# Taking the first layer's projection out of a two-layer convolution kernel: its matrix folded into the convolution's weights, and the second norm taken from second moments of x

## The chip, the core and the metric

The kernel runs on one core of a Trainium2 chip. TensorE (PE in the rows) multiplies matrices, VectorE (DVE), ScalarE (ACT) and GpSimd (POOL) work element by element, SyncE (SP) issues the transfers. The engines run their own instruction lists in order and meet at semaphores. The metric is the device time of one execution in microseconds, here the median of three runs.

## The reference

The input x is 8 images of 128 channels by 128 x 128 pixels. Two layers follow one another, each a normalisation over 32 groups of 4 channels, a mixing step, and a residual.

```python
def _gn(v, G=32, eps=1e-5):     # mean and variance over a group's 4 channels and all pixels
    ...
# layer 0: linear attention of 4 heads
qkv = jnp.einsum('bchw,oc->bohw', x, w_qkv)
k = jax.nn.softmax(k, axis=-1)                       # over the 16384 pixels
context = jnp.einsum('bhdn,bhen->bhde', k, v)
out = jnp.einsum('bhde,bhdn->bhen', context, q)
y = jnp.einsum('bchw,oc->bohw', out, w_out) + b_out[None, :, None, None]
# layer 1: a 3x3 convolution, 128 channels to 128, zero padding
x = x + _L0_conv_ref(_gn(x), L0_conv_w_qkv, L0_conv_w_out, L0_conv_b_out)
x = x + _L1_conv_ref(_gn(x), L1_conv_weight)
```

Because the context is a 32 x 32 matrix for each head, the whole of layer 0 is one 128 x 128 matrix for each image, applied to every pixel, plus a bias: x1 = A x + b. A depends on the whole image through the softmax, so it is known only after all pixels of the image have been read once.

## The kernel before

**Attention.** An image is 16 blocks of 1024 pixels. For a block, `key` (line 458) multiplies the scaled key weights with the block, `running_max` (L732, VectorE) takes the running maximum, `exp_block` (L579 and L581, ScalarE) the exponential and the factor by which older sums shrink. `turn` transposes a half block of x (L470) and of the exponentials (L477) on TensorE, `evict` (L590, L593, ScalarE) copies both out of PSUM, `gram_product` (L490) multiplies them over the pixels, and `add_gram` (L739, VectorE) adds the result to the sum `gram`.

**The matrix.** After block 15 a chain of small steps alternates between the two engines: `fold` on VectorE (L747 to L764), `chain` on TensorE (L497 to L507). It ends with the matrix `a_full` and the bias.

**Projection.** `project` (L519) loads all 16 blocks of x a second time and multiplies them with `a_full`; ScalarE adds the bias into the whole-image buffer `x1_img` (L607) and sums squares for the second norm (L609). The scale `rstd1` of that norm is ready only after the last block.

**Convolution.** It runs in a Winograd form along the rows: a tile of 16 rows needs 6 units, and an image has 8 tiles, so 48 units. VectorE and GpSimd make the transformed rows (`differences`, `far`, `weigh`, `near`, `outer`, `ends`), ScalarE rounds them to fp32r (`high`, L618), VectorE takes the remainder (`low`, L799). A unit on TensorE is 9 matmuls of 512 columns (L420 to L422): three taps, each high with high, high with low, low with high. ScalarE and VectorE then put the products together into `stage` (L642 to L649, L810 to L841) and SyncE writes it out. The three PSUM banks of `conv_ps` pass from unit to unit.

**Order.** `step_events` writes out one list for all engines; each engine takes its own kinds of event from it, in the list's order. While an image's attention and projection run, the convolution of the image before is spread between them: 2 units beside a block of attention, 1 beside a block of projection. The statistics of the next image (`statistics`, L700, VectorE) are spread in the same way. Image 0 has no convolution beside it and the last image's convolution runs alone.

## Time and profile before

| | us |
|---|---|
| median of 3 runs | 1877.17 (1877.05 to 1879.34) |
| the profiled execution, whole | 1873.21 |
| its span, first to last instruction | 1871.4 |
| TensorE busy in it | 1765.8 (94%) |
| VectorE busy in it | 1433.2 (77%) |
| ScalarE busy in it | 1032.2 (55%) |

The profile is of one execution. A busy time counts an instruction from its start to its end; neighbours on one engine overlap by a little, so the distance between two starts tells what one costs in a row of them. The granted clock is a share of 2.4 GHz, the upper of TensorE's two levels.

### The profile page before, as it was taken

To read this page: it belongs to the slowest core of one execution; us is meant where nothing else is said; L and a number is where in the kernel's file an instruction comes from. 1 tells how busy PE (TensorE), PEld (TensorE's weight loads), DVE (VectorE), ACT (ScalarE), POOL (GpSimd) and SP (SyncE) were. 2 spreads that over 40 slices of the span, in tenths; PEclk is the share of its full clock that TensorE was granted. 3 is DMA by queue.
4 is the path that set the end of the run, shared out by engine and by line. 5 is a ranking of instruction groups with operands and counts; after the bars stand their busy time and mean duration, and the time that the engine had idled before them with its cause. 6 is when DMAs were issued, how large, how long until landed. Compare 5 with 4: busy or idle time off the path is not lost.

```text
span 1871.4 us, 24123 instructions
## 1 busy us (share of the span) xinstructions
PE 1765.8 (94%) x8712; PEld 1311.1 (70%) x8712; DVE 1433.2 (77%) x2027; ACT 1032.2 (55%) x1551; POOL 193.8 (10%) x89
## 2 busy tenths in 40 slices
PE   2997999999999999999999999999999999998886
PEld 1763778667786688767777678766777667775665
DVE  5643878787878787788787888787777877766998
ACT  1648555665547655475555755566553855557222
POOL 1000011101001101110101110110111011011111
PEclk9999999999999999999999999999999999999999
DMA  7556344464436443473444634455343633234111
GB/s 273 165 158 225 102 125 146 159 201 124 147 129 204 151 139 120 147 234 104 146 141 129 236 119 130 135 192 178 114 148 134 202 102 102 87 105 140 63 56 79
DMA packets 65059, 271.05 MB, mean 145 GB/s; under 512 B 7344, under 2 KB 8624, under 8 KB 55728
## 3 DMA queue, kind: packets, MB, share of 16 engines
q1 hardware_dynamic: 63360, 268.46, 43.8%
q8 instruction: 72, 1.18, 0.3%
q10 hardware_dynamic: 1584, 1.05, 0.2%
q14 instruction: 43, 0.35, 0.1%
HBM read 202.38 MB, written 67.11 MB: 144 GB/s over the span
## 4 chain that ended last, share of the span: by engine, by line
PE 65%; issue 15%; DVE 11%; ACT 4%; POOL 3%; DMA 1%; SPq 0%; ACTq 0%; DVEq 0%; POOLq 0%
PE gram_ps L490 12%; PE wide_ps L458 10%; PE conv_ps L420 10%; PE conv_ps L421 10%; PE conv_ps L422 9%; PE wide_ps L470 5%; PE wide_ps L477 5%; PE wide_ps L519 3%; POOL diffs L940 2%; DVE win_lo L799 1%; ACT wide_ps L609 1%; DMA x_img<-in_x 1%; ACT win_hi L618 1%; DVE stage L841 1%; ACT x_img L607 1%
## 5 line engine op out<-in xcount | busy, mean ns | idle before, releaser
L420 PE MATMUL conv_ps<-win_hi,wc_hi 128*128 128x512 f32 x1152 | 520.4, 452 | 26.4 <-DVE far_sum L811 12.1
L421 PE MATMUL conv_ps<-win_lo,wc_hi 128*128 128x512 f32 x1152 | 462.4, 401 | 0.0
L422 PE MATMUL conv_ps<-win_hi,wc_lo 128*128 128x512 f32 x1152 | 460.9, 400 | 0.0
L590 ACT ACTIVATE xt<-wide_ps 128x512 f32<-128x512 f32 x256 | 153.0, 598 | 433.3 <-PE wide_ps L470 433.2
L940 POOL TENSOR_TENSOR diffs<-x_img 128x1024 f32<-128x1024 f32 x64 | 171.8, 2685 | 1308.2 <-ACT near_sb L649 1282.0
L618 ACT ACTIVATE win_hi<-points,rstd 128x1024 fp32r<-128x1024 f32 x192 | 220.8, 1154 | 146.3 <-DVE points L790 42.9
L799 DVE SCALAR_TENSOR_TENSOR win_lo<-points,rstd,win_hi 128x1024 fp32r<-128x1024 f32 x192 | 258.1, 1348 | 40.8 <-ACT win_hi L618 40.8
L420 PEld LDWEIGHTS conv_ps<-win_hi,wc_hi 128*128 128x128 f32 x1152 | 219.5, 191 | 93.5 <-issue 47.3
L490 PE MATMUL gram_ps<-xt,et 128*128 128x129 f32 x2048 | 255.7, 275 | 15.9 <-ACT et L593 8.8
L490 PEld LDWEIGHTS gram_ps<-xt,et 128*128 128x128 f32 x2048 | 248.0, 191 | 30.6 <-ACT xt L590 9.7
L421 PEld LDWEIGHTS conv_ps<-win_lo,wc_hi 128*128 128x128 f32 x1152 | 220.4, 191 | 59.4 <-issue 21.5
L519 PE MATMUL wide_ps<-x_ring,a_full 128*128 128x512 f32 x512 | 246.4, 605 | 12.5 <-ACT wide_ps L609 11.2
L422 PEld LDWEIGHTS conv_ps<-win_hi,wc_lo 128*128 128x128 f32 x1152 | 219.0, 190 | 55.8
L458 PE MATMUL wide_ps<-x_ring,wk_now 128*128 128x512 f32 x512 | 244.6, 601 | 1.4 <-DVE wk_now L724 1.3
L732 DVE TENSOR_SCALAR_CACHE_REDUCE e_block<-wide_ps,neg_max 128x1024 f32<-128x1024 f32 x128 | 164.2, 1282 | 77.0 <-PE wide_ps L458 77.0
L607 ACT ACTIVATE x_img<-wide_ps,x_bias 128x1024 f32<-128x1024 f32 x128 | 142.8, 1116 | 101.9 <-DVE x_bias L764 52.3
L470 PEld LDWEIGHTS wide_ps<-ident,x_ring 128*128 128x128 f32 x1024 | 127.4, 142 | 88.8 <-issue 62.1
L579 ACT ACTIVATE e_block<-wide_ps,neg_max 128x1024 f32<-128x1024 f32 x128 | 143.4, 1121 | 59.2 <-DVE e_block L732 58.8
L519 PEld LDWEIGHTS wide_ps<-x_ring,a_full 128*128 128x128 f32 x512 | 94.1, 191 | 100.9 <-issue 88.5
L700 DVE BATCH_NORM_STATS2 x_stats<-x_pair 128x6 f32<-128x512 f32 x224 | 148.7, 687 | 18.4 <-DMA x_pair<-in_x 18.4
L470 PE MATMUL wide_ps<-ident,x_ring 128*128 128x128 f32 x1024 | 155.8, 275 | 4.7 <-ACT xt L590 4.7
L477 PE MATMUL wide_ps<-ident,e_block 128*128 128x128 f32 x1024 | 155.6, 275 | 3.3 <-ACT e_block L579 3.1
(102 smaller groups left out, 1751.4 us busy)
## 6 DMA issues: line engine op xcount, KB each, us to landing
x_ring<-in_x SPq DMA_DIRECT2D x256, 512.0 KB, 4.0
out<-stage SPq DMA_DIRECT2D x64, 1024.0 KB, 4.8
x_pair<-in_x SPq DMA_DIRECT2D x112, 512.0 KB, 3.5
x_img<-in_x SPq DMA_DIRECT2D x8, 1024.0 KB, 12.9
stage<-in_w_top ACTq DMA_DIRECT2D x1, 192.0 KB, 21.4
stage<-in_w_middle ACTq DMA_DIRECT2D x1, 192.0 KB, 22.7
stage<-in_w_bottom ACTq DMA_DIRECT2D x1, 192.0 KB, 23.9
ident<-in_identity ACTq DMA_DIRECT2D x1, 64.0 KB, 5.3
```

Source lines behind the costliest of these rows:

```text
L420: pe.matmul(ps_out, w_hi, m_hi, start=start, stop=False)
L421: pe.matmul(ps_out, w_hi, m_lo, start=False, stop=False)
L422: return pe.matmul(ps_out, w_lo, m_hi, start=False, stop=stop)
L458: last = pe.matmul(key_ps[:, h * HALF:(h + 1) * HALF], wk_now[:, :], x_ring[:, b % RING, h * HALF:(h + 1) * HALF], start=True, stop=True)
L470: last = pe.transpose(xt_ps[:, s * 128:(s + 1) * 128], x_ring[:, b % RING, h * HALF + s * 128:h * HALF + (s + 1) * 128], ident[:, :])
L477: last = pe.transpose(et_ps[:, s * 128:(s + 1) * 128], e_block[:, b % 2, h * HALF + s * 128:h * HALF + (s + 1) * 128], ident[:, :])
L490: last = pe.matmul(gram_ps[:, 0:GRAM], et[:, h, s, :], xt[:, h, s, :], start=(h == 0 and s == 0), stop=(h == 1 and s == SUB - 1))
L519: pe.matmul(wide_ps[:, 2 * (g % 2) + h, :], a_full[:, :], x_ring[:, r % RING, h * HALF:(h + 1) * HALF], start=True, stop=True).then_inc(pr ...
L618: act.activation(inner(pair_of(win_hi, pair)), pair_of(points, pair), ACT.Identity, scale=rstd1[:, 0:1]).then_inc(win_hi_ready, 1)
L732: dve.tensor_scalar(e_block[:, b % 2, :], key_ps, 1.0, neg_max[:, (b - 1) % 4:(b - 1) % 4 + 1], ALU.mult, ALU.min, accum_out=neg_max[:, b ...
L799: dve.scalar_tensor_tensor(out=inner(pair_of(win_lo, pair)), in0=pair_of(points, pair), scalar=rstd1[:, 0:1], in1=inner(pair_of(win_hi, pa ...
L940: pool.tensor_tensor(diffs[:, 0:4:3], above[:, 0:4:3], below[:, 0:4:3], ALU.subtract).then_inc(outer_ready, 1)
```

## The change

There is no projection any more. The convolution reads x itself (tiles of 18 rows, loaded again into `x_tile`), and its weights are multiplied for each image by the matrix: `compose` on TensorE makes the six units' weights in PSUM, ScalarE and VectorE split them into `wc_hi` and `wc_lo`. What the bias does through the taps is added where a product leaves PSUM (`take_near`, now three ScalarE instructions, and `row_end` at the top and bottom rows).

The second norm needs the mean square of A x + b. It is taken from the second moments of x: for every block ScalarE rounds the transposed x to fp32r (`part_high`, event `split`), VectorE takes the remainder (`part_low`), TensorE multiplies the high part with both (`moment_product`, event `cov`, 8 matmuls of 256 columns into the bank that the gram uses), VectorE adds (`add_moments`). The chain grows from 6 to 9 steps on TensorE: a product of matrix and moments (step 6), the group mean of the squares (7) and nine matrix-vector products for the taps' sums (8).

The attention of all 8 images is now one stream of 128 blocks. The convolution of an image begins two blocks after the image's attention has ended (`LAG`) and runs 3 units beside each block, so the chain of an image lies beside blocks 0, 1 and 2 of the next. Blocks 0 to 17 of the stream have no unit beside them; the last 54 units have no attention beside them. The buffers `xt` and `et` are doubled. The statistics of images 2 to 7 are two ScalarE passes over a block instead of two VectorE instructions.

```diff
+UNITS_PER_BLOCK = 3
+LAG = 2
...
+        first_unit = UNITS_PER_BLOCK * (s - BLOCKS - LAG)
+        def work(n):
+            out.extend(unit_events(first_unit + n) if first_unit >= 0 else [])
+        begins, follows, composes = b == 0 and chained, b == 1 and chained, b == LAG and chained
...
+        out += [("turn", s, 0)]
+        if begins:
+            chain(0)
+        if follows:
+            chain(6)
+        if composes:
+            out.extend(compose_events(p, (0, 1, 2)))
+        out += [("key", s + 1)] if s + 1 < ALL_BLOCKS else []
+        out += [("evict", s, 0)]
+        if composes:
+            out.extend(compose_events(p, (3, 4, 5)))
+        work(0)
+        if begins:
+            chain(1)
+        if follows:
+            chain(7)
+        out += [("cov", s - 1), ("add_cov", s - 1)] if s else []
+        out += [("turn", s, 1)]
+        if begins:
+            chain(2)
+        out += [("max", s + 1)] if s + 1 < ALL_BLOCKS else []
+        out += [("evict", s, 1)]
+        if follows:
+            out.append(("root", p))
         work(1)
-        out += [("key", 1, 0)] if following else []
-        work(1)
-        out += [("max", 1, 0)] if following else []
-        out += [("norm_sum",), ("norm_mean",)]
-        out += [("exp", 1, 0)] if following else []
-        out += [("edge", TILES - 1), ("norm_eps",), ("sum_low", TILES - 1), ("norm_std",), ("sum_high", TILES - 1)]
-        if not conv:
-            out = [e for e in out if e[0] not in CONV_KINDS]
-            out += [("differences", TILES), ("far", TILES), ("weighted", TILES), ("near", TILES), ("outer", TILES),
-                    ("ends", TILES)]
-    if not attend:
-        work(CONV_UNITS)
-        out += [("edge", TILES - 1), ("sum_low", TILES - 1), ("sum_high", TILES - 1)]
+        if begins:
+            chain(3)
+            out += [("exp", s + 1)]
+            work(2)
+            chain(4)
+            out += [("gram", s), ("split", s)]
+            chain(5)
+            out += [("add_gram", s)]
+        else:
+            out += [("gram", s)]
+            out += [("exp", s + 1)] if s + 1 < ALL_BLOCKS else []
+            out += [("split", s)]
+            work(2)
+            if follows:
+                chain(8)
+            out += [("add_gram", s)]
+        out.append(("load", s + RING))
+        if q + 1 < IMAGES:
+            out += [("pivot", q + 1)] if b == 0 and q else []
+            for _ in range(0 if b > 12 else 2 if b % 4 == 3 else 1):
+                j = next(pending, None)
+                if j is not None:
+                    out += [("stat", q + 1, j), ("load_stat", BLOCKS * q + j + 2)]
+            out += {13: [("moments", q + 1), ("mean", q + 1), ("deviation", q + 1)],
+                    14: [("variance", q + 1), ("eps", q + 1), ("scale_key", q + 1)]}.get(b, [])
...
+            def compose(p, u):
+                pe.wait_ge(chain_in, CHAIN * p + CHAIN)
+                if u >= CONV_BANKS:
+                    pe.wait_ge(weights_low, UNITS * p + u - CONV_BANKS + 1)
+                elif p:
+                    pe.wait_ge((near_summed, origin_added, edge_added)[u], TILES * p)
+                bank = conv_ps[:, u % CONV_BANKS, :]
+                if u < WITH_CENTRE:
+                    pe.matmul(bank[:, 0:2 * CH], a_dev[:, :], base[:, u, 0:2 * CH], start=True, stop=True)
+                    last = pe.matmul(bank[:, 2 * CH:3 * CH], a_dev[:, :], wc_made[:, u, :], start=True, stop=True)
+                else:
+                    last = pe.matmul(bank[:, 0:3 * CH], a_dev[:, :], base[:, u, :], start=True, stop=True)
+                last.then_inc(composed, 1)
...
-                if i == 0 and t:
-                    pe.wait_ge(near_summed, tile_of(p, t))
-                elif i == 1 and t:
-                    pe.wait_ge(origin_added, tile_of(p, t))
-                elif i == 2 and t:
-                    pe.wait_ge(edge_added, tile_of(p, t))
...
+            def moment_product(s):
+                q, b = divmod(s, BLOCKS)
+                pe.wait_ge(part_low_ready, s + 1)
+                pe.wait_ge(gram_added, s + 1)
+                if s:
+                    pe.wait_ge(cov_added, s)
+                if b == BLOCKS - 1 and q + 1 < IMAGES:
+                    pe.wait_ge(chain_in, CHAIN * q + 3)
+                elif b == 0 and q:
                     pe.wait_ge(var1_ready, q)
-                pe.wait_ge(gram_added, (BLOCKS + 1) * q + b + 1)
-                for h in range(2):
-                    pe.wait_ge(xt_ready, HALVES * q + 2 * b + h + 1)
-                    pe.wait_ge(et_ready, HALVES * q + 2 * b + h + 1)
-                    for s in range(SUB):
-                        last = pe.matmul(gram_ps[:, 0:GRAM], et[:, h, s, :], xt[:, h, s, :],
-                                         start=(h == 0 and s == 0), stop=(h == 1 and s == SUB - 1))
-                last.then_inc(gram_done, 1)
...
-            def project(q, g):
-                r = BLOCKS + g
-                if g == 0:
-                    pe.wait_ge(chain_in, CHAIN * q + MATRICES + 1)
-                pe.wait_ge(ring_loaded[r % RING], 16 * (2 * BLOCKS // RING * q + r // RING + 1))
-                if g >= 2:
-                    pe.wait_ge(squares_ready, BLOCKS * q + g - 1)
-                for h in range(2):
-                    pe.matmul(wide_ps[:, 2 * (g % 2) + h, :], a_full[:, :], x_ring[:, r % RING, h * HALF:(h + 1) * HALF],
-                              start=True, stop=True).then_inc(proj_done, 1)
...
-                per = BLOCK // WIDTH
-                act.activation(x1_img[:, 1 + per * g:1 + per * (g + 1), :], group_ps.rearrange("c (r w) -> c r w", w=WIDTH),
-                               ACT.Identity, bias=x1_bias[:, 0:1]).then_inc(x1_ready, 1)
-                act.activation(group_ps, group_ps, ACT.Square, bias=x1_bias[:, 0:1],
-                               accum_out=squares[:, g:g + 1]).then_inc(squares_ready, 1)
+            def part_high(s):
+                act.wait_ge(xt_ready, 2 * s + 2)
+                if s >= 2:
+                    act.wait_ge(cov_done, s - 1)
+                act.activation(x_parts[:, s % 2, :, 0, :], xt[:, s % 2, :, 1:GRAM], ACT.Identity).then_inc(part_high_ready, 1)
...
+            def statistics(i, j):
+                n = BLOCKS * (i - 1) + j
+                if j == 0:
+                    act.wait_ge(pivot_ready, i - 1)
+                act.wait_ge(pair_loaded[n % 2], 16 * (n // 2 + 1))
+                act.activation(x_pair[:, n % 2, :], x_pair[:, n % 2, :], ACT.Identity, bias=neg_pivot[:, 0:1],
+                               accum_out=x_sums[:, 0, j:j + 1]).then_inc(stat_summed, 1)
+                act.wait_ge(stat_summed, n - BLOCKS + 1)
+                act.activation(x_pair[:, n % 2, :], x_pair[:, n % 2, :], ACT.Square,
+                               accum_out=x_sums[:, 1, j:j + 1]).then_inc(stat_done, 1)
...
+            def part_low(s):
+                dve.wait_ge(part_high_ready, s + 1)
+                dve.tensor_tensor(x_parts[:, s % 2, :, 1, :], xt[:, s % 2, :, 1:GRAM],
+                                  x_parts[:, s % 2, :, 0, :].bitcast(f32), ALU.subtract).then_inc(part_low_ready, 1)
+            def add_moments(s):
+                dve.wait_ge(cov_done, s + 1)
+                if s % BLOCKS == 0:
+                    dve.tensor_copy(cov[:, :], cov_ps).then_inc(cov_added, 1)
+                else:
+                    dve.wait_ge(cov_added, s)
+                    dve.tensor_tensor(cov[:, :], cov[:, :], cov_ps, ALU.add).then_inc(cov_added, 1)
```

What moves on the engines shows at three places. The names are the program's: `cov` is the sum of moments, `x_parts` the high and low part of x, `chain_in` counts VectorE's chain steps, `gram_added` the finished `add_gram`.

VectorE in one steady block that carries units 0 and 1 of a tile, before:

```order
L739 SCALAR_TENSOR_TENSOR gram<-gram,alpha,gram_ps 128x129 [waits gram_added,alpha_ready,gram_done]
L700 BN_STATS x_stats<-x_pair 128x6 [waits pair_loaded1]
L831 TENSOR_TENSOR stage<-stage,conv_ps 128x4x128 [waits near_summed,unit_done]
L773 TENSOR_TENSOR diffs<-x_img 128x1024 [waits points_ready]
L838 TENSOR_TENSOR stage<-stage,far_sum 128x4x256 [waits edge_added,origin_added,far_summed]
L732 TENSOR_SCALAR e_block,neg_max<-wide_ps,neg_max 128x1024 [waits key_done,max_ready]
L841 SCALAR_TENSOR_TENSOR stage<-far_sum,stage 128x4x256
L799 SCALAR_TENSOR_TENSOR win_lo<-points,rstd,win_hi 128x8x128 [waits win_hi_ready]
L777 SCALAR_TENSOR_TENSOR points<-diffs 128x512 [waits differences_ready]
L779 SCALAR_TENSOR_TENSOR points<-diffs 128x512
L739 SCALAR_TENSOR_TENSOR gram<-gram,alpha,gram_ps 128x129 [waits gram_added,alpha_ready,gram_done]
```

and after, with units 0, 1 and 2:

```order
L1016 TENSOR_TENSOR stage<-stage,far_sum 128x4x256 [waits edge_added,origin_added,far_summed]
L880 TENSOR_TENSOR cov<-cov,gram_ps 128x256 [waits cov_added,cov_done]
L855 TENSOR_SCALAR e_block,neg_max<-wide_ps,neg_max 128x1024 [waits key_done,max_ready]
L1019 SCALAR_TENSOR_TENSOR stage<-far_sum,stage 128x4x256
L974 TENSOR_TENSOR win_lo<-points,win_hi 128x8x128 [waits win_hi_ready]
L952 SCALAR_TENSOR_TENSOR points<-diffs 128x512 [waits differences_ready]
L954 SCALAR_TENSOR_TENSOR points<-diffs 128x512
L871 TENSOR_TENSOR x_parts<-xt,x_parts 128x8x128 [waits part_high_ready]
L984 TENSOR_TENSOR far_sum<-far_sb,conv_ps 128x4x128 [waits out_made,far_taken,unit_done]
L985 SCALAR_TENSOR_TENSOR far_sum<-conv_ps,far_sb 128x4x128
L959 SCALAR_TENSOR_TENSOR weighted<-x_tile 128x1024
L866 SCALAR_TENSOR_TENSOR gram<-gram,alpha,gram_ps 128x129 [waits gram_added,alpha_ready,gram_done]
```

Between two sums of the gram there are now two more instructions, L880 and L871, each behind a wait for another engine, and the sum itself (L866) stands behind both and behind a third unit's work.

TensorE at the image's end, where the next image's norm is worked out, before:

```order
L421 MATMUL conv_ps<-win_lo,wc_hi 128x512
L422 MATMUL conv_ps<-win_hi,wc_lo 128x512
L523 MATMUL gram_ps<-moments,gmat 128x1 [waits moments_ready]
L519 MATMUL wide_ps<-x_ring,a_full 128x512 [waits squares_ready,ring_loaded1]
L519 MATMUL wide_ps<-x_ring,a_full 128x512
L523 MATMUL gram_ps<-var_in,gmat 128x1 [waits var_in_ready]
L519 MATMUL wide_ps<-x_ring,a_full 128x512 [waits squares_ready,ring_loaded2]
L519 MATMUL wide_ps<-x_ring,a_full 128x512
```

and after, at the end of block 14:

```order
L468 MATMUL conv_ps<-win_lo,wc_hi 128x512
L469 MATMUL conv_ps<-win_hi,wc_lo 128x512
L579 MATMUL gram_ps<-var_in,gmat 128x1 [waits gram_added,var_in_ready]
L529 MATMUL wide_ps<-ident,x_ring 128x128 [waits xt_ready]
L529 MATMUL wide_ps<-ident,x_ring 128x128 x3
L536 MATMUL wide_ps<-ident,e_block 128x128 [waits et_ready,exp_ready]
L536 MATMUL wide_ps<-ident,e_block 128x128 x3
L520 MATMUL wide_ps<-x_ring,wk_now 128x512 [waits ring_loaded0,exp_ready,wk_ready]
L520 MATMUL wide_ps<-x_ring,wk_now 128x512
```

The small product with `var_in` waited for VectorE's statistics alone and stood between projections; now it waits for `gram_added` of the same block too, and the next block stands behind it. The product with `moments` stands in the same way at the end of block 13.

TensorE in the chain, before:

```order
L421 MATMUL conv_ps<-win_lo,wc_hi 128x512
L422 MATMUL conv_ps<-win_hi,wc_lo 128x512
L519 MATMUL wide_ps<-x_ring,a_full 128x512 [waits ring_loaded0,chain_in]
L519 MATMUL wide_ps<-x_ring,a_full 128x512
L505 MATMUL gram_ps<-means,a_full 128x2 [waits chain_in]
L519 MATMUL wide_ps<-x_ring,a_full 128x512 [waits ring_loaded1]
L519 MATMUL wide_ps<-x_ring,a_full 128x512
L507 MATMUL gram_ps<-x_means,gmat 128x1 [waits chain_in]
L420 MATMUL conv_ps<-win_hi,wc_hi 128x512 [waits far_summed,win_lo_ready]
```

and after, in block 0 of the next image:

```order
L468 MATMUL conv_ps<-win_lo,wc_hi 128x512
L469 MATMUL conv_ps<-win_hi,wc_lo 128x512
L595 MATMUL gram_ps<-ident,a_full 128x128 [waits chain_in]
L596 MATMUL gram_ps<-means,a_full 128x2
L553 MATMUL gram_ps<-xt,et 128x129 [waits xt_ready,chain_in,et_ready,cov_added,gram_added]
L553 MATMUL gram_ps<-xt,et 128x129 x3
L553 MATMUL gram_ps<-xt,et 128x129 [waits et_ready,xt_ready]
L553 MATMUL gram_ps<-xt,et 128x129 x3
L579 MATMUL gram_ps<-x_means,gmat 128x1 [waits chain_in]
L529 MATMUL wide_ps<-ident,x_ring 128x128 [waits xt_ready]
```

The gram product L553 of block 0 now waits for a chain step of VectorE (`chain_in`), where before a projection and a unit followed the chain's products.

## Rows read from the trace of the kernel before

**Rows 1.** The page, part 1: busy us, share of the span, instructions.

```profile
PE 1765.8 (94%) x8712; PEld 1311.1 (70%) x8712; DVE 1433.2 (77%) x2027; ACT 1032.2 (55%) x1551; POOL 193.8 (10%) x89
```

**Rows 2.** Timeline, one steady attention block: start us, us, engine, line, operation, shape, count.

```profile
910.57 0.60 PE L470 MATMUL wide_ps<-ident,x_ring 128*128 128x128 f32 x4
...
911.45 1.88 PE L458 MATMUL wide_ps<-x_ring,wk_now 128*128 128x512 f32 x4
...
913.16 0.60 PE L470 MATMUL wide_ps<-ident,x_ring 128*128 128x128 f32 x4
...
913.65 1.28 DVE L732 TENSOR_SCALAR_CACHE_REDUCE e_block<-wide_ps,neg_max 128x1024 f32<-128x1024 f32 x1
...
914.85 1.22 DVE L841 SCALAR_TENSOR_TENSOR stage<-far_sum,stage 128x1024 f32<-128x1024 f32 x1
...
914.97 1.12 ACT L579 ACTIVATE e_block<-wide_ps,neg_max 128x1024 f32<-128x1024 f32 x1
...
915.99 0.29 ACT L581 ACTIVATE alpha<-neg_max 128x1 f32<-128x1 f32 x1
...
916.16 1.95 PE L490 MATMUL gram_ps<-xt,et 128*128 128x129 f32 x16
...
918.39 0.35 DVE L739 SCALAR_TENSOR_TENSOR gram<-gram,alpha,gram_ps 128x129 f32<-128x129 f32 x1
...
920.08 0.60 PE L470 MATMUL wide_ps<-ident,x_ring 128*128 128x128 f32 x4
```

**Rows 3.** Timeline, two convolution matmuls of one unit, one after the other.

```profile
1500.94 0.40 PE L422 MATMUL conv_ps<-win_hi,wc_lo 128*128 128x512 f32 x1
...
1501.18 0.40 PE L420 MATMUL conv_ps<-win_hi,wc_hi 128*128 128x512 f32 x1
```

**Rows 4.** Three attention blocks: span, busy PE, PEld, DVE, ACT, POOL (x), clock, DMA, GB/s.

```profile
1551.90:1580.40 28.50, 28.50 (x163) 22.77 (x162) 20.29 (x27) 15.10 (x24) 2.38 (x1) 1.00 0.29 93
```

**Rows 5.** Groups by line and shape: busy us, mean ns of one, idle before.

```profile
L618 ACT ACTIVATE win_hi<-points,rstd 128x1024 fp32r<-128x1024 f32 x192 | 220.8, 1154 | 146.3 <-DVE points L790 42.9 <-PE conv_ps L422 34.8 <-DVE points L779 34.2
...
L810 DVE TENSOR_TENSOR far_sum<-far_sb,conv_ps 128x512 f32<-128x512 f32 x64 | 43.8, 684 | 19.6 <-PE conv_ps L422 18.1 <-issue 1.3
```

**Rows 6.** Timeline of image 0: three ScalarE exponentials, and its first convolution matmul.

```profile
45.80 1.12 ACT L579 ACTIVATE e_block<-wide_ps,neg_max 128x1024 f32<-128x1024 f32 x1
...
117.71 1.12 ACT L579 ACTIVATE e_block<-wide_ps,neg_max 128x1024 f32<-128x1024 f32 x1
...
123.20 1.12 ACT L579 ACTIVATE e_block<-wide_ps,neg_max 128x1024 f32<-128x1024 f32 x1
...
189.10 0.80 PE L420 MATMUL conv_ps<-win_hi,wc_hi 128*128 128x512 f32 x1 [0.64 <-DVE win_lo L799]
```

**Rows 7.** Timeline, from the last gram sum to TensorE's first chain step.

```profile
128.93 0.35 DVE L739 SCALAR_TENSOR_TENSOR gram<-gram,alpha,gram_ps 128x129 f32<-128x129 f32 x1 [3.35 <-PE gram_ps L490]
...
129.86 0.33 PE L497 MATMUL gram_ps<-ident,gram 128*128 128x128 f32 x1 [0.97 <-DVE gram L748]
```

**Rows 8.** Timeline, VectorE's scaled key weights of two images in succession.

```profile
394.72 2.37 DVE L724 TENSOR_SCALAR wk_now<-wk_raw,rstd 128x128 f32<-128x128 f32 x1 [0.67 <-POOL rstd L955]
...
615.22 2.36 DVE L724 TENSOR_SCALAR wk_now<-wk_raw,rstd 128x128 f32<-128x128 f32 x1 [0.67 <-POOL rstd L955]
```

**Rows 9.** The last image alone: its first matmul, and one tile's busy time.

```profile
1731.04 0.79 PE L420 MATMUL conv_ps<-win_hi,wc_hi 128*128 128x512 f32 x1 [5.54 <-DVE win_lo L799]
...
1767.00:1784.00 17.00, 14.12 (x53) 10.66 (x52) 16.90 (x18) 4.43 (x7) 2.67 (x1) 0.90 0.15 62
```

**Rows 10.** A TensorE wait, and the clock granted in the stretch behind it.

```profile
187.13 1.33 PE L490 MATMUL gram_ps<-xt,et 128*128 128x129 f32 x8 [4.52 <-ACT et L593]
...
190.00:194.00 4.00, 4.00 (x13) 3.14 (x13) 1.59 (x3) 3.12 (x4) 0.00 (x0) 0.50 0.00 0
```

**Rows 11.** Timeline, a VectorE operation beside GpSimd's.

```profile
1739.87 2.99 POOL L940 TENSOR_TENSOR diffs<-x_img 128x1024 f32<-128x1024 f32 x1 [12.20 <-ACT near_sb L649]
...
1740.51 2.90 DVE L789 TENSOR_TENSOR points<-weighted 128x512 f32<-128x512 f32 x1
```

1019 lines of the change are left out of this document (531 added, 488 removed).

## The prediction

> **What bounds the kernel now.** The page shows TensorE busy for 94% of the span [rows 1]. Whether it is truly full is read from one steady stretch: in the timeline one attention block of 9.50 us passes on TensorE without a gap, turn 0.88, key 1.71, turn, unit, gram 1.71, unit, until the next turn at 920.08 [rows 2]. One convolution matmul follows the other after 0.235 us [rows 3], so a unit of 9 costs 2.12; with 1.71 for a projection of the key's shape, a projection block costs 3.83. Sixteen of each are 213.3 us. The period from image to image is 220.50 [rows 8]: TensorE waits only 7 us per image. Image 0 alone runs at 5.49 us per block (117.71 to 123.20), and its first unit starts at 189.10 [rows 6]. The last image starts at 1731.04 [rows 9] and takes 140 us; there VectorE is busy 16.90 of 17 us, TensorE 14.12 [rows 9]. So the middle is bound by TensorE's sum, the end by VectorE.
>
> **The steady block.** Removed are projections of 16 x 1.71 = 27.4 us of TensorE per image. Added per block are one more unit's share (the 48 units now lie in 16 blocks, three each) and 8 moment matmuls. The trace has no fp32r matmul of 256 columns. The nearest rows are the gram's records, 1.71/16 = 0.107 each with two passes over 129 columns [rows 2], and the convolution's 0.235 for 512 columns [rows 3]; I take half of the latter, 0.118, since it is the same kind at half the width: 8 x 0.118 = 0.94 per block, between 0.86 and, if width did not count, 1.88. The block becomes 9.50 + 2.12 + 0.94 = 12.56 us and 16 of them 201.0. By the sums alone that is 12.3 us per image less than 213.3.
>
> The Trainium skill, page "TensorE: Matmul & The Clock Gate", section "Back-to-back issue gap", gives 262 cycles of the warm clock for 256 columns, an estimate of 0.109 us per matmul. By it the block would be 12.49, and the whole about 8 us less than forecast.
>
> Can the others keep up? VectorE has 20.29 busy us in three attention blocks without statistics [rows 4], that is one tile plus three times maximum (1.20) and gram sum (0.35) [rows 2]: 15.6 for the tile. Two new blocks hold a tile, two maxima and gram sums (3.1), two `part_low` (a 128x1024 operation, 1.2 like the 1.22 of its neighbours [rows 2]) and two moment sums (128x256 from PSUM, about 0.46 between 0.35 for 129 and 0.68 for 512 columns [rows 2, 5]): 22.0 of 25.1 us. ScalarE trades 2.2 us of projection for 1.15 of `split` [rows 5] and, in images 1 to 6, some 2.5 of statistics per block, and stays near 80%. So TensorE should stay full in the steady blocks, but not by much.
>
> **What the order costs.** With the block's start at 0, TensorE's moments end at 5.65. VectorE adds them (6.2), takes the maximum (7.5) and unit B's share; ScalarE is free after the second half's copies and one more instruction, exponential from 8.6, factor to 9.9 (1.0 and 0.3 [rows 2]), `split` to 11.05; `part_low` to 12.3, then the third unit's 2.4 to 3.0, then the gram sum: it ends at 15.1 to 15.6, 2.5 to 3.0 us into the next block. In the steady state nobody needs it before the next moments at 4.7. But whatever stands on TensorE between two blocks and waits for it stops everything behind it.
>
> *Next image's norm.* The product with `moments` at the end of block 13 waits for the gram sum (15.6) and four small operations (0.8): a wait of 3.9. At the end of block 14 the product with `var_in` waits 2.6, and the key behind it 0.8 for the root and the scaled weights. With 0.6 for the products: 8 us per image. Before, neither waited for a gram sum.
>
> *Block 0.* From the gram sum's start to the chain's first product 0.93 pass [rows 7], so it starts at 3.6 where the turn ended at 0.9: 2.75 waited. Steps 1 to 3 find their inputs nearly in time (0.5). Step 4 waits 1.2, since VectorE must finish unit B's 3.5 (914.85 to 918.39 [rows 2]) before its fold. The gram waits for the fold behind unit C's share: 2.75. With 1.8 of products: 9.0. *Block 1:* waits of 1.0 for the gram sum and the norm's root, 0.5 of products, 2.0 for nine matrix-vector products (18 records at 0.107): 3.5. *Block 2:* composing six units of 384 fp32 columns costs 3.9 (the key's 1.71 for 1024 columns), and the fourth waits 1.8 until VectorE, behind the last tile's sums, has split the first: 5.7. Together 18.2 us per image where the whole chain now costs part of 7.
>
> The period is 201.0 + 18.2 + 8 = 227.2, against 220.5.
>
> **The two ends.** The start to the second exponential at 45.80 [rows 6] stays. Then each block of image 0 runs round a loop: exponential 1.0, factor 0.3, `split` 1.15, `part_low` 1.2, gram sum 0.35, moments 0.94, their sum 0.45, maximum 1.3, with three passages of some 0.15: 7.1 in place of 5.49. Fifteen of these end at 152; VectorE's weight preparation (5.8), double statistics (3.7), the first tile (9.5) and the next image's norm (8) stand in the loop, 179. Blocks 16 and 17 with a chain and no units cost 14 and 12.5, the composing 7.5: first unit at 213.5, 24 later than 189.1. Six periods lead to 1577; 14 blocks of the last attention (173) to 1750; the last tile of image 6 with a chain between VectorE-bound units, then steps 6 to 8, root and composing, 38: 1788; the last image 139, unchanged in what VectorE does: **1927**. With the 1.8 us outside the span as before, 1929 for a profiled execution against 1873.21; the median stands 4 above that run, so **1933 us**, 3% slower.
>
> **The rivals.**
> *TensorE's sum decides (faster).* If the gram sum came before the block's end (VectorE a few microseconds earlier: exponential at 6 rather than 8.6), the waits of 9.4 in the chain and 7.3 at the norm would go and the period be 210.5. Six periods save 100 us: 1833. For it speaks that the attention blocks before pass without any gap; against it, that VectorE, ScalarE and VectorE must follow one another inside one block. Point of decision: a gram sum that ends before 12.6.
> *The loop does not fit.* If VectorE loses more, the same loop sets the steady block. One VectorE operation beside GpSimd's took 2.90 [rows 11] where operations of 512 columns take 0.68 [rows 5]. Such a loss of 2.2 per tile, 22.0 + 2.2, with 0.6 per block of waiting for `split`, is 25.4 for two blocks and stretches along the chain to about 13.1: 110 x 0.5 = 55 more, 1988.
> *Width does not count for the moments.* At 0.235 each the block is 13.5, and image 0's loop 8.0: 1933 + 110 x 0.94 + 15 = 2050.
>
> The clock: behind a wait of 4.52 us it stood at 0.50, the lower level of 1.2 GHz, for the 4 us from 190 to 194 [rows 10], which cost about half of those. The waits of 3.9 come near. The skill's same page, section "HAM oscillation", says that idle gaps between bursts put TensorE back to half rate. By that rule, one drop of 2 us per image, or two, makes 1947 to 1960; the sum goes without it and the range takes it in.
>
> **How the numbers follow.** Forecast as walked (1885 to 1965): 0.62. Loop: 0.15. Width: 0.04. TensorE's sum or most of the way to it: 0.19, of which 0.16 below the before and 0.03 level with it. A walk that finds the waits right but too long reaches down to 1870. A measurement here can tell about 0.2%, 1873.4 to 1880.9. Faster 0.17, the same 0.04, slower 0.79. The range from 1868 to 1998 takes in the forecast and the loop and leaves most of TensorE's sum and the width out.
>
> **What would show it.** In the profile after: distance from turn to turn near 12.56 in steady blocks with no TensorE wait; waits of TensorE on the gram sum at the ends of blocks 13 and 14 and on VectorE's folds in block 0, summing to some 17 us per image; a period of 227; the first unit near 213; image 0 at 7.1 per block; a last image of about 139. A gram sum that ends inside its block, or moments longer than 1.1 per block, would make it wrong.

## The result, and where the time went

The changed kernel takes 1924.74 us (median of four runs, 1922.41 to 1932.04) against 1877.11 for the kernel before in the same runs: 1.0264 times, interval 1.0229 to 1.0298. Forecast were 1933 us, inside a range of 1868 to 1998. The profiled execution took 1923.43 us, its span is 1921.6.

Page of the changed kernel, part 1, to be read beside [rows 1]:

```profile
PE 1754.2 (91%) x9552; PEld 1416.6 (74%) x9552; DVE 1515.0 (79%) x2231; ACT 1111.8 (58%) x1881; POOL 203.7 (11%) x93
```

TensorE is busy for 11.6 us less than before although the span is 50.2 us longer; VectorE for 82 us more. Where the 50 us lie:

| us | before | forecast | after |
|---|---|---|---|
| start to the first unit | 189.1 | 213.5 | 209.0 |
| first unit to the last image's first unit | 1541.9 | 1574.5 | 1584.8 |
| last image alone | 140.4 | 139 | 127.8 |
| span | 1871.4 | 1927 | 1921.6 |

The two borders, timeline of the changed kernel:

```profile
209.01 0.48 PE L467 MATMUL conv_ps<-win_hi,wc_hi 128*128 128x512 f32 x1
...
1793.78 0.47 PE L467 MATMUL conv_ps<-win_hi,wc_hi 128*128 128x512 f32 x1
```

**The steady block.** Timeline of one steady block, from turn to turn, with its moments and two gram sums of VectorE; below it the busy time in two such blocks (columns as in [rows 4]):

```profile
931.67 0.60 PE L529 MATMUL wide_ps<-ident,x_ring 128*128 128x128 f32 x4
...
932.54 1.88 PE L520 MATMUL wide_ps<-x_ring,wk_now 128*128 128x512 f32 x4
...
934.80 0.34 DVE L866 SCALAR_TENSOR_TENSOR gram<-gram,alpha,gram_ps 128x129 f32<-128x129 f32 x1
...
936.38 1.11 PE L574 MATMUL gram_ps<-x_parts 128*128 128x256 f32 x8
...
937.32 0.60 PE L529 MATMUL wide_ps<-ident,x_ring 128*128 128x128 f32 x4
...
944.24 0.60 PE L529 MATMUL wide_ps<-ident,x_ring 128*128 128x128 f32 x4
...
946.25 0.34 DVE L866 SCALAR_TENSOR_TENSOR gram<-gram,alpha,gram_ps 128x129 f32<-128x129 f32 x1
```

```profile
936.00:961.12 25.12, 25.12 (x144) 20.56 (x143) 22.55 (x31) 18.71 (x33) 3.27 (x2) 1.00 0.54 187
```

From turn to turn pass 12.57 us (12.56 forecast), TensorE has no gap, and the clock stands at 1.00. Eight moments take 937.32 - 936.38 = 0.94. The gram sum ends 3.5 us into its next block, or 2.4 in the other parity (946.59 - 944.24). In images 1 to 6 ten distances in a row from key to key are 12.53 to 12.58. Sixteen such blocks would be 201 us, 19.5 under the period of before.

**The image's boundary.** The period from image to image, by VectorE's scaled key weights, is 228.8 to 230.4, on average 229.4 (before 220.5, forecast 227.2): 28.4 us above sixteen steady blocks. These weights for two images in succession:

```profile
1065.72 0.29 DVE L846 TENSOR_SCALAR wk_now<-wk_raw,rstd 128x128 f32<-128x128 f32 x1 [0.66 <-POOL rstd L1072]
...
1294.75 0.29 DVE L846 TENSOR_SCALAR wk_now<-wk_raw,rstd 128x128 f32<-128x128 f32 x1 [0.66 <-POOL rstd L1072]
```

TensorE at the ends of blocks 13 and 14, and the clock behind the first wait:

```profile
812.99 0.40 PE L469 MATMUL conv_ps<-win_hi,wc_lo 128*128 128x512 f32 x1
...
816.25 0.59 PE L579 MATMUL gram_ps<-moments,gmat 128*128 128x1 f32 x2 [2.86 <-DVE moments L825]
...
818.44 3.62 PE L520 MATMUL wide_ps<-x_ring,wk_now 128*128 128x512 f32 x4
...
824.37 1.12 PE L574 MATMUL gram_ps<-x_parts 128*128 128x256 f32 x8
...
834.50 0.35 PE L579 MATMUL gram_ps<-var_in,gmat 128*128 128x1 f32 x2 [2.11 <-DVE gram L866]
...
836.05 3.48 PE L520 MATMUL wide_ps<-x_ring,wk_now 128*128 128x512 f32 x4 [0.27 <-DVE wk_now L846]
```

```profile
816.00:818.00 2.00, 1.75 (x8) 1.75 (x9) 1.22 (x8) 0.09 (x1) 0.00 (x0) 0.50 0.81 205
...
820.00:822.00 2.00, 2.00 (x4) 0.82 (x3) 0.41 (x1) 0.23 (x1) 0.00 (x0) 0.50 0.63 249
822.00:824.00 2.00, 2.00 (x9) 1.59 (x8) 0.00 (x0) 0.00 (x0) 0.00 (x0) 0.81 0.00 0
```

The two products wait 2.86 and 2.11 us, as forecast behind VectorE's late work. What the forecast's sum did not hold: behind the first wait the clock stands at 0.50, the 1.2 GHz level, until about 823 (compare [rows 10]). From the key to the moments pass 824.37 - 818.44 = 5.93 us, in the steady block above 936.38 - 932.54 = 3.84. The same follows behind the second wait (0.57 from 836 to 840). The image shown is the one that loses most here: from the last unit of block 13 to the first turn of block 0, images 1 to 6 lose 7.5 to 11.2 us over two steady blocks, on average 9.2.

TensorE in block 0, and the fourth composing in block 2:

```profile
852.29 0.33 PE L587 MATMUL gram_ps<-ident,gram 128*128 128x128 f32 x1 [1.72 <-DVE gram L890]
...
857.15 1.19 PE L574 MATMUL gram_ps<-x_parts 128*128 128x256 f32 x8 [0.48 <-DVE chain_sb L894]
...
864.76 0.33 PE L595 MATMUL gram_ps<-ident,a_full 128*128 128x128 f32 x1 [0.85 <-DVE a_full L898]
...
867.76 3.78 PE L553 MATMUL gram_ps<-xt,et 128*128 128x129 f32 x16 [2.55 <-issue]
...
894.37 0.67 PE L481 MATMUL conv_ps<-base,a_dev 128*128 128x256 f32 x2 [1.42 <-DVE wc_lo L1037]
```

Chain step 0 waits 1.72 us, the moments behind step 1 0.48, step 4 0.85, the gram 2.55 and the composing 1.42. The gram's row names no releaser ("issue"); an order of the chain tried below names one. Its sixteen matmuls start at 867.76 and the next product at 871.33: 3.57 us in place of 1.71, again at the lower clock (0.51 from 867 to 874).

**The two ends.** In the plain blocks of image 0, exponentials follow each other after 6.75 us (timeline, ScalarE):

```profile
59.12 1.11 ACT L665 ACTIVATE e_block<-wide_ps,neg_max 128x1024 f32<-128x1024 f32 x1
...
65.87 1.11 ACT L665 ACTIVATE e_block<-wide_ps,neg_max 128x1024 f32<-128x1024 f32 x1
```

In the last image a tile takes 15.5 us, before 17.57. GpSimd's operation and VectorE's remainder beside it, and a stretch as in [rows 9]:

```profile
1818.06 4.74 POOL L1083 TENSOR_TENSOR diffs<-x_tile 128x1024 f32<-128x1024 f32 x1 [13.94 <-ACT near_sb L711]
1818.12 1.22 DVE L974 TENSOR_TENSOR win_lo<-points,win_hi 128x1024 fp32r<-128x1024 f32 x1
```

```profile
1827.00:1844.00 17.00, 14.90 (x58) 11.54 (x57) 16.90 (x20) 5.18 (x9) 4.72 (x1) 0.90 0.44 171
```

VectorE is as full as before (16.90 of 17), but GpSimd's operation is now the one that is stretched, to 4.74 us, and the remainder takes 1.22. In the kernel before the same pair reads:

```profile
1774.24 2.67 POOL L940 TENSOR_TENSOR diffs<-x_img 128x1024 f32<-128x1024 f32 x1 [14.91 <-ACT near_sb L649]
...
1774.59 3.41 DVE L799 SCALAR_TENSOR_TENSOR win_lo<-points,rstd,win_hi 128x1024 fp32r<-128x1024 f32 x1
```

### The profile page after: what moved, and what is told of

Read it like the earlier page. It is cut to its first block and busy times, and to the rows that moved or that the text cites. A ratio compares the mean times of both kernels' runs of the same rounds, so it can differ in the third digit from the quotient of the medians.

```text
span 1921.6 us, 26665 instructions
## 1 busy us (share of the span) xinstructions
PE 1754.2 (91%) x9552; PEld 1416.6 (74%) x9552; DVE 1515.0 (79%) x2231; ACT 1111.8 (58%) x1881; POOL 203.7 (11%) x93
## 5 line engine op out<-in xcount | busy, mean ns | idle before, releaser
L1083 POOL TENSOR_TENSOR diffs<-x_tile 128x1024 f32<-128x1024 f32 x64 | 189.2, 2956 | 1121.0 <-ACT near_sb L711 1112.9
L553 PE MATMUL gram_ps<-xt,et 128*128 128x129 f32 x2048 | 264.4, 283 | 22.7 <-issue 22.5
L553 PEld LDWEIGHTS gram_ps<-xt,et 128*128 128x128 f32 x2048 | 258.4, 198 | 35.8 <-issue 25.8
L705 ACT ACTIVATE win_hi<-points 128x1024 fp32r<-128x1024 f32 x192 | 204.1, 1063 | 138.8 <-DVE points L954 76.0
L871 DVE TENSOR_TENSOR x_parts<-xt,x_parts 128x1024 fp32r<-128x1024 f32 x128 | 156.3, 1221 | 152.5 <-ACT x_parts L687 152.5
L520 PE MATMUL wide_ps<-x_ring,wk_now 128*128 128x512 f32 x512 | 257.8, 628 | 1.5 <-DVE wk_now L846 1.5
L974 DVE TENSOR_TENSOR win_lo<-points,win_hi 128x1024 fp32r<-128x1024 f32 x192 | 238.8, 1245 | 0.0
L574 PEld LDWEIGHTS gram_ps<-x_parts 128*128 128x128 f32 x1024 | 137.9, 190 | 32.5 <-DVE x_parts L871 12.6
L574 PE MATMUL gram_ps<-x_parts 128*128 128x256 f32 x1024 | 145.9, 285 | 9.1 <-DVE chain_sb L894 3.3
L681 ACT ACTIVATE et<-wide_ps 128x512 f32<-128x512 f32 x256 | 151.7, 593 | 2.4 <-PE wide_ps L536 2.4
L880 DVE TENSOR_TENSOR cov<-cov,gram_ps 128x256 f32<-128x256 f32 x120 | 50.3, 419 | 126.5 <-PE gram_ps L574 125.5
## 6 DMA issues: line engine op xcount, KB each, us to landing
x_tile<-in_x SPq DMA_DIRECT2D x4, 512.0 KB, 12.6
```

The lines of the kernel that those rows point to most:

```text
L520: last = pe.matmul(key_ps[:, h * HALF:(h + 1) * HALF], wk_now[:, :], x_ring[:, s % RING, h * HALF:(h + 1) * HALF], start=True, stop=True)
L553: last = pe.matmul(gram_ps[:, 0:GRAM], et[:, s % 2, h, i, :], xt[:, s % 2, SUB * h + i, :], start=(h == 0 and i == 0), stop=(h == 1 and i ...
L574: last = pe.matmul(cov_ps, x_parts[:, s % 2, i, 0, :], x_parts[:, s % 2, i, :, :].rearrange("n k c -> n (k c)"), start=(i == 0), stop=(i = ...
L705: act.activation(inner(pair_of(win_hi, pair)), pair_of(points, pair), ACT.Identity).then_inc(win_hi_ready, 1)
L974: dve.tensor_tensor(inner(pair_of(win_lo, pair)), pair_of(points, pair), inner(pair_of(win_hi, pair)).bitcast(f32), ALU.subtract).then_inc ...
L1083: pool.tensor_tensor(diffs[:, 0:4:3], above[:, 0:4:3], below[:, 0:4:3], ALU.subtract).then_inc(outer_ready, 1)
```

## The experiments

The theory: the steady block is what TensorE's sum makes it, and the loss lies where a single TensorE step at an image's boundary stands behind VectorE's queue, with the lower clock behind the longer waits. The rivals are named with each run. Each edit is shown against the changed kernel, or against the kernel of the run that it builds on.

**The norm's products moved inside their blocks.**

```diff
         out += [("cov", s - 1), ("add_cov", s - 1)] if s else []
+        out += [("moments", q + 1)] if norm and b == 13 else []
         out += [("turn", s, 1)]
+        out += {13: [("mean", q + 1)], 14: [("variance", q + 1)]}.get(b, []) if norm else []
...
-            out += {13: [("moments", q + 1), ("mean", q + 1), ("deviation", q + 1)],
-                    14: [("variance", q + 1), ("eps", q + 1), ("scale_key", q + 1)]}.get(b, [])
```

> The two products of the next image's norm move from the ends of blocks 13 and 14 to the place behind the second turn, between the moments and the gram of the same block; VectorE does its part ahead of the second unit's share. Theory (the products wait because they stand behind VectorE's queue at a block's end): in the changed kernel TensorE loses 36.3 - 25.1 = 11.2 us per image there, 5.1 of it waiting, 0.7 products, the rest at the lower clock. The waits of 2.86 and 2.11 us should shrink below 0.6, the granted clock stay at 1.00 through blocks 13 and 14, the period fall from 229.4 to 219 or 220, and the time by 7 x 10 to about 1855 us, below the kernel before. Rival (VectorE's queue as a whole is too long, so that the wait only moves to the gram of block 13 or to the first step of the chain): the sum of waits per image stays, and the time stays between 1905 and 1925.

Measured: 1868.82 us, 0.9958 of the kernel before (0.9941 to 0.9975), 56 us under the changed kernel. The two products:

```profile
787.18 0.38 PE L582 MATMUL gram_ps<-moments,gmat 128*128 128x1 f32 x2 [0.44 <-DVE moments L828]
...
800.08 0.28 PE L582 MATMUL gram_ps<-var_in,gmat 128*128 128x1 f32 x2
```

One waits 0.44 us, the other not at all, and the period is 220.1 to 220.2: 9.2 us per image went, where the theory said 10. It falls short of 70 in sum because of that, because the boundaries of images 0 and 1 gained only 4.6 and 7.8, and because the stretch behind the last norm is 2.8 longer. The 11.2 us that the theory started from are those of the image that loses most, not the average of 9.2.

**The same waits, filled.**

```diff
                     elif what == "mean":
+                        again(BLOCKS * (at[0] - 1) + 14, 24)
...
                     elif what == "variance":
+                        again(BLOCKS * (at[0] - 1) + 15, 20)
```

`again` repeats transposes of the next block's first turn, as many as its second argument says.

> Nothing is moved. Ahead of the two norm products TensorE repeats transposes of the next turn, 24 before the first and 20 before the second, at 0.109 us each: 2.6 and 2.2 us of work that nobody needs, in the time in which it waits 2.86 and 2.11 us anyway. Theory (the lower clock behind the two waits comes from TensorE's idle time): the granted clock stays at 1.00 behind both products, the key there takes 1.71 us in place of 2.6, the period falls by about 4.9 us to 224.5, the time by 7 x 4.9 to about 1890 us. Rival (the clock falls there for another reason, or the time at the lower clock is hidden by VectorE): period and time stay, 1920 to 1930 us.

Measured: 1900.88 us, a period of 225.3 (226.4 for the first of five). TensorE behind the filled wait, and the clock:

```profile
808.25 0.38 PE L586 MATMUL gram_ps<-moments,gmat 128*128 128x1 f32 x2 [0.24 <-DVE moments L834]
...
809.40 1.88 PE L520 MATMUL wide_ps<-x_ring,wk_now 128*128 128x512 f32 x4
```

```profile
808.00:810.00 2.00, 1.76 (x13) 1.52 (x13) 1.42 (x9) 0.76 (x2) 0.00 (x0) 1.00 0.90 248
```

The products are no earlier, but the clock stays at 1.00, and from the key to the moments (at 813.23) pass 3.83 us, as in a steady block. Work that nobody needs shortens the kernel by 24 us, 4.1 us in a period. About 3.2 of these lie across the ends of blocks 13 to 15; the other 0.9 lie in block 0, where no edit was made and the clock stood at 0.50 for half as long as in the changed kernel.

**The gram sum ahead of the third unit's share.**

```diff
+            out += [("add_gram", s)]
             out += [("split", s)]
             work(2)
...
-            out += [("add_gram", s)]
```

> On VectorE the gram sum of a block is moved ahead of the remainder for the moments and of the third unit's share (not in block 0 of an image). It then ends at about 11.4 us of a block of 12.56, inside its block. Theory A (the late gram sum itself is the wait, as the prediction put it): the wait of 2.11 us at the product with var_in goes, the first chain step's 1.72 too, about 4 us of waiting and 2 of lower clock per image, the time falls by some 40 us to 1885. Theory B (everything that VectorE does at a block's end is late, the gram sum is only its last entry): behind the product come VectorE's small addition, GpSimd's root and the scaled key weights, which stay behind the third unit's share; the wait moves to the key (about 2.4 us), the chain's first step still waits for the scaling of the gram; the time stays within 8 us of 1924.

Measured: 1909.79 us. The wait at the product with `var_in` went, and the key waits in its place; two images in succession, and the clock in both behind the wait for the moments, now 2.93 us (2.86 before):

```profile
600.71 3.10 PE L520 MATMUL wide_ps<-x_ring,wk_now 128*128 128x512 f32 x4 [1.97 <-DVE wk_now L847]
...
827.00 1.98 PE L520 MATMUL wide_ps<-x_ring,wk_now 128*128 128x512 f32 x4 [1.99 <-DVE wk_now L847]
```

```profile
581.00:583.00 2.00, 1.29 (x6) 1.29 (x7) 1.15 (x11) 0.00 (x0) 0.00 (x0) 0.50 0.53 87
...
810.00:812.00 2.00, 1.03 (x9) 1.03 (x10) 1.35 (x11) 0.03 (x1) 0.00 (x0) 1.00 0.44 87
```

Theory B is right on the waits: the key waits 1.97 to 1.99 us, step 0 of the chain 1.83. The gram sum as such was not the cause; VectorE's queue at a block's end was. The time still fell by 15 us, for a reason neither had foreseen. In every second image the same wait of 2.93 us leaves the clock at 1.00, and there three distances from key to key, across the ends of blocks 13 to 15, sum to 45.7 us in place of 50.3. In the changed kernel they average 48.9 over six images, here 48.0: that is 6 of the 13 us between the two spans. Another 3.3 lie ahead of the first unit (205.67 for 209.01), and some 3 in block 0, where the clock stood at 0.50 for a shorter time in five of seven images.

**The chain.** First the two output sums, which go beside the next image's units.

```diff
-        out += [("row_end", t), ("edge", t), ("sum_low", t), ("sum_high", t)] if last else []
+        out += [("row_end", t), ("edge", t)] if last else []
```

> The two last output sums of an image (1.22 us each on VectorE) leave the end of its last tile, where they stand ahead of the split of the new weights, and go beside the first two units of the next image, as at every other tile. Theory (the fourth composing waits for VectorE, which is behind with those sums): the wait of 1.42 us at the fourth composing falls below 0.4, block 2 becomes shorter by about 1.2 us, the time by 7 x 1.2 to about 1915 us. Rival (the wait is for ScalarE's rounding of the new weights, which VectorE's part follows): the wait stays above 1.2 and the time at 1924.

Measured: 1909.56 us. The distance from the key of block 2 to that of block 3 falls from 16.35 to 14.70 in images 2 to 7; the composing no longer waits. The rest of the gain lies mainly across the ends of blocks 13 to 15, where no edit was made: the three distances there average 48.4 where they were 48.9, with the clock at 0.50 for a shorter time.

Then the chain's steps, from step `step_of`, 0 in block 0 and 4 in block 1:

```diff
+            chain(step_of + 1)
+            out += [("turn", s, 1)] + moments_of + [("max", s + 1), ("evict", s, 1)]
+            out += events[0][:1]
+            chain(step_of + 2)
+            out += events[0][1:] + [("exp", s + 1)] + events[1][:1]
+            chain(step_of + 3)
```

> The chain's steps are spread: 0 to 3 in block 0 and 4 to 7 in block 1, behind the key, behind unit A (with the second turn between it and the moments), behind unit B and behind unit C (the gram behind it), step 8 behind the second turn of block 2; VectorE's fold stands ahead of the unit's share. Theory (block 0 loses its time because chain steps stand right behind a step of VectorE's that is queued behind a unit's share): the waits of 1.72, 0.48, 0.85, 2.55 and 0.34 us shrink to 1.5 in sum and the low clock behind the gram's wait goes; blocks 0 to 2 fall from 53.2 us over the usual three (key to key: 15.4 + 20.9 + 17.2 + 16.4, four distances, 19.6 above four blocks of 12.56) to some 11 above, the period from 229.4 to 221 or 222, the time to about 1870 us. Rival (VectorE is full: block 1 now holds four folds, 3 us, on top of 11.3 of 12.56 us): the waits reappear at the composing and in block 2, the period stays above 226 and the time above 1900.

Measured: 1908.81 us, period 225.3: half of the forecast gain. The waits came back one step on, at the composing:

```profile
881.29 0.67 PE L483 MATMUL conv_ps<-base,a_dev 128*128 128x256 f32 x2 [2.82 <-DVE wc_lo L1018]
```

All three moves in one kernel:

> All three moves at once: the norm's products inside blocks 13 and 14, the chain spread over blocks 0 to 2, the two output sums later. Theory (the loss of the changed kernel is where single TensorE steps stand behind VectorE at an image's boundary, each with its own place, so that the moves add up): period 220.1 as with the norm alone, less 8 for the chain and 1.2 for the sums, 211; 1869 - 7 x 9 = 1806 us, 0.96 of the kernel before. Rival (VectorE's queue limits the stretch of blocks 0 to 2 whatever the places): 1840 to 1865 us.

Measured: 1855.09 us, 0.9875 of the kernel before (0.9851 to 0.9898), period 218.4. Two waits stand in blocks 0 and 1:

```profile
828.86 3.39 PE L554 MATMUL gram_ps<-xt,et 128*128 128x129 f32 x16 [1.78 <-DVE a_full L884]
...
837.85 2.74 POOL L1069 TENSOR_TENSOR diffs<-x_tile 128x1024 f32<-128x1024 f32 x1 [29.23 <-ACT near_sb L697]
...
838.49 2.24 DVE L899 SCALAR_TENSOR_TENSOR second<-cov 128x128 f32<-128x128 f32 x1
```

The gram of block 0 waits 1.78 us, here with the fold behind step 3 named as releaser. And `second`, whose two operands lie in SBUF (the engines' buffer, as against PSUM), takes 2.24 us beside GpSimd's operation, elsewhere 0.28; the moments of block 1 wait 2.19 us for it. Both were then to be taken away: `second` is made one fold earlier, and unit B's share in block 0 goes behind the fold (against the run before):

```diff
-            out += events[0][1:] + [("exp", s + 1)] + events[1][:1]
+            out += (events[0][1:] if follows else []) + [("exp", s + 1)] + events[1][:1]
             chain(step_of + 3)
+            out += [] if follows else events[0][1:]
```

> The three moves together showed two waits left in the chain: the gram of block 0 waited 1.78 us for the fold behind step 3, which VectorE reached only behind unit B's share, and the lower clock followed (3.39 us for the gram in place of 1.71); and the moments of block 1 waited 2.19 us because the sum named second took 2.24 us beside GpSimd in place of 0.28. Here unit B's share in block 0 goes behind that fold, and second is made one step earlier, in the fold behind step 4. Theory (each wait has its own place): 1.8 + 2.1 + 2.0 go, the period falls from 218.4 to 212 or 213, the time to 1855 - 7 x 5.5, about 1817 us. Rival (VectorE is full there, so the postponed share makes the next units or the chain wait): the period stays above 217, the time at 1845 to 1855 us.

Measured: 1847.61 us, 0.9854 (0.9838 to 0.9871), period 217.1. Step 4 now waits for the gram of block 0:

```profile
833.75 0.30 PE L584 MATMUL gram_ps<-ident,a_full 128*128 128x128 f32 x1 [2.59 <-DVE gram L849]
```

So the gram sum of block 0 goes ahead of unit C's share (against this run):

```diff
-            out += [("gram", s), ("split", s)] + events[1][1:]
+            out += [("gram", s), ("split", s)] + ([] if begins else events[1][1:])
         out += [("add_gram", s)]
+        out += events[1][1:] if begins else []
```

> In the run before this one the wait of the gram in block 0 did not vanish but moved: with unit B's share postponed, VectorE took the gram of block 0 out of PSUM only behind unit C's share, and step 4 of the chain waited 2.59 us for that, with the lower clock behind it. Here the gram of block 0 is taken out ahead of unit C's share. Theory (one more place of the same kind): the wait of step 4 falls below 0.5, the clock stays up in block 1, the period falls from 217.0 by 4 to 5 us to 212 to 213, the time to about 1817 us. Rival (VectorE has more to do in blocks 0 and 1 than TensorE, so a wait appears wherever a step of the chain needs it next, in block 1 or at the composing): the period stays above 216, the time above 1840.

Measured: 1856.01 us, period 218.4. That wait fell to 0.26, and two others stood in its place:

```profile
835.57 0.35 PE L571 MATMUL gram_ps<-x_means,gmat 128*128 128x1 f32 x2 [1.18 <-DVE a_rows L897]
...
837.70 0.66 PE L538 MATMUL wide_ps<-ident,x_ring 128*128 128x128 f32 x4 [1.77 <-ACT xt L666]
```

The rival is right in its numbers: three orders of the chain gave 218.4, 217.1 and 218.4. Whether spreading the chain gave anything, the norm and the sums alone tell:

> Two of the moves without the chain: the norm's products inside blocks 13 and 14, and the two output sums beside the next image's first units. Theory (spreading the chain only moved its waits): the period is 220.1 less 1.65, 218.5, as with all three moves (218.4), the time 1869 - 7 x 1.65, about 1857 us. Rival (spreading the chain did contribute): the period is above 219.5 and the time above 1862 us.

Measured: 1856.32 us, period 218.5. Spreading gave nothing in two of its three orders and 1.4 us per image in the best. The rival's reason, that VectorE is full there, is not borne out: in blocks 0 to 2 of the run with all three moves (turn to turn, 814.48 to 868.42) it is busy for 44.08 of 53.94 us, TensorE for 48.80; in the steady block it is fuller, 22.55 of 25.12. What the rows show is a row of steps that the two engines take in turn, where each handover falls behind something else in one of the two lists. Whether an order exists that avoids it stays open.

Last, the two moves with the gram's wait in block 0 filled (against the run before):

```diff
+                if q and b == 0:
+                    again(s + 1, 22)
```

> The run beside it, with 22 transposes of the next turn repeated ahead of the gram of block 0, where TensorE waits 2.55 us anyway. Nothing else is moved. Theory (the lower clock in blocks 0 and 1 follows from this one wait): the gram there takes 1.71 us in place of 2.5 to 3.6, the granted clock stays at 1.00, the period falls by 1.5 to 2.7 us, the time by 10 to 19 to about 1842 us, the lowest of these kernels. Rival (what TensorE gains there it waits for again at the next step that needs VectorE): the period and the time stay, 1857 us.

Measured: 1845.51 us, 0.9835 of the kernel before (0.982 to 0.9849), the lowest of all. The gram of block 0 and the clock behind it without the filling, then the clock behind it with the filling:

```profile
835.08 2.55 PE L561 MATMUL gram_ps<-xt,et 128*128 128x129 f32 x16 [2.56 <-issue]
```

```profile
836.00:838.00 2.00, 2.00 (x14) 2.00 (x14) 0.11 (x3) 0.00 (x0) 0.00 (x0) 0.60 0.00 0
```

```profile
832.00:834.00 2.00, 2.00 (x20) 1.85 (x19) 1.15 (x6) 0.00 (x0) 0.00 (x0) 1.00 0.00 0
```

The clock stays at 1.00, and the period falls from 218.5 to 217.0. The gram is no earlier, it starts 2.84 us behind step 4's second product in both: the lower clock cost 1.5 us here.

**The last image.**

```diff
-                    pool.wait_ge(near_taken, t)
+                    pool.wait_ge(near_begun, t)
```

`near_begun` is raised by the first of `take_near`'s three instructions.

> GpSimd's operation on a tile is released by the first of the three ScalarE instructions of take_near in place of the third, so it starts some 0.3 us earlier against VectorE, as in the kernel before. Theory (whether a VectorE operation is held up beside GpSimd's depends on which of the two starts first): in the last image the remainder operation of 1.22 us beside it becomes 3.4 us as in the kernel before, a tile takes 17.6 us in place of 15.5, the last image 138 us in place of 124 to 128, the time about 1937 us. Rival (it is the form of the remainder instruction, which has lost its scale operand, that spares it): a tile stays at 15.5 us and the time at 1923.

Measured: 1929.57 us; a tile of the last image still takes 15.50. GpSimd's operation starts 0.36 us ahead of the remainder, as in the kernel before (1774.24 and 1774.59), and still is the one that is stretched:

```profile
1821.19 5.04 POOL L1086 TENSOR_TENSOR diffs<-x_tile 128x1024 f32<-128x1024 f32 x1 [13.63 <-ACT near_sb L710]
...
1821.55 1.22 DVE L977 TENSOR_TENSOR win_lo<-points,win_hi 128x1024 fp32r<-128x1024 f32 x1
```

The theory of the start fell. The other, the instruction's form:

```diff
-                dve.tensor_tensor(inner(pair_of(win_lo, pair)), pair_of(points, pair),
+                dve.scalar_tensor_tensor(out=inner(pair_of(win_lo, pair)), in0=pair_of(points, pair), scalar=one[:, 0:1],
```

> The changed kernel, with only the form of the remainder instruction as in the kernel before: three operands, points times a scale column (here all ones) minus the high part, in place of points minus high part. Theory (the scale operand makes the instruction wait for GpSimd's operation to end, where without it GpSimd's operation is the one that is stretched): in the last image one remainder per tile becomes 3.4 us in place of 1.22, GpSimd's operation 2.7 us in place of 4.7, a tile 17.6 us in place of 15.5, the time about 14 us longer, 1939 us. Rival (the form does not matter, only the surroundings of the two instructions): a tile stays at 15.5 us, the time at 1920 to 1930 us.

Measured: 1940.11 us, 15.4 over the changed kernel, with a tile of 17.6:

```profile
1840.55 2.40 POOL L1086 TENSOR_TENSOR diffs<-x_tile 128x1024 f32<-128x1024 f32 x1 [15.21 <-ACT near_sb L712]
1840.60 3.43 DVE L975 SCALAR_TENSOR_TENSOR win_lo<-points,one,win_hi 128x1024 fp32r<-128x1024 f32 x1
```

The scale operand alone brings back the 3.43 us, and GpSimd's operation is through in 2.40. The last image takes 138.9 us (127.8 without it), and the remaining 4 us of the difference lie elsewhere.

## Why the prediction was right, point by point

- **Steady block** (12.56, TensorE full, VectorE 22.0 of 25.1): measured 12.56, no gap, 22.55. The moments' 0.118 each is right. The estimate of 0.109 from the Trainium skill ("TensorE: Matmul & The Clock Gate", section "Back-to-back issue gap") is too low here: eight took 0.94 us, 0.118 each. The rivals of width and of a loop in the steady block fell with this.
- **Gram sum 2.5 to 3.0 us into the next block**: 2.4 and 3.5. So the rival in which TensorE's sum decides, with its point at 12.6, fell too; what it would have brought is seen in part where the norm's waits are gone.
- **Next image's norm, 8 us**: measured 9.2 on average, 11.2 in the image shown (from the unit's end ahead of the first product, 813.23, to the first turn of block 0, 849.53, pass 36.3 us, two steady blocks are 25.1). The waits were shorter than forecast, 2.86, 2.11 and at most 0.27 for 3.9, 2.6 and 0.8. The lower clock came on top; the run that took it away alone gained about 3.2 here.
- **Blocks 0 to 2, 18.2 us**: waits of 1.72, 0.48, 0.85, 2.55, 0.34 and 1.42 where 2.75, 0.5, 1.2, 2.75, 1.0 and 1.8 were set; from the turn of block 0 (849.53) to that of block 3 (906.55) pass 57.0 us, 19.3 over three steady blocks. Too much waiting and too little clock cancelled again.
- **Period 227.2**: 229.4, with the two errors against each other. The waits sum to 12.6 us in the image shown, where the prediction's own sign was some 17. The prediction had the lower clock as a rival outside the sum, at 2 us per image or twice that. Behind waits of 2.1 to 2.9 us it belonged into the sum, at about 5.6 us per image (4.1 and 1.5 by the two fillings, the second in a kernel with two of the moves). The Trainium skill ("TensorE: Matmul & The Clock Gate", section "HAM oscillation") says that idle gaps between bursts put TensorE back to half rate; both fillings bear this out (0.50 became 1.00). The equal wait of 2.93 us in every second image, with the clock at 1.00, shows that the gap's length alone does not settle it.
- **Image 0, 7.1 per block, first unit at 213.5**: 6.75 and 209.0. The loop has the members that were named; neighbours on one engine overlap, so a sum of durations is some 5% too long here. No run changed image 0: that the loop makes its 20 us is read from the rows alone.
- **Transition 38 us**: 41.3 (from the last attention block's end at 1752.5 to 1793.78), 6.6 us of it one wait for `second`. The clock stood at 0.50 from 1775 to 1792, which the forecast did not have either.
- **Last image 139, "unchanged in what VectorE does"**: 127.8. This step failed. The remainder had lost its scale operand, and with it the 2.2 us per tile that [rows 11] showed for another operation; the row was used for a rival and not for the last image. With the scale operand put back the last image took 138.9.

In sum the forecast was 5.4 us above the span, from -4.5, +10.3 and -11.2: the mechanism of the steady block and of the boundary was right, and the accuracy of the sum is partly luck.

## What to carry to other kernels

A small product that stands on the bound engine between two blocks, behind the last entry of another engine's queue, costs its wait, and the lower clock behind the wait; move it to where its inputs have long been ready, which gave 56 us here. Where such a wait can't be moved, compare it with repeated harmless work in the same place, which here delayed nothing and kept the clock. Spreading a chain that passes from engine to engine gave 1.4 us per image at best here, because each wait that went came back at another handover; try its parts one by one, since their gains did not add up.
